# Row scatters that no longer wait for their landing, paced by the stage in whose background they run

### What does this kernel compute?

```
edge_index = jnp.stack([src, dst])
x = x + L0_gnn(layernorm(x), edge_index, ...)
x = x + L0_ffn(layernorm(x), ...)              # top half of the rows through gelu(x w1 + b1) w2 + b2
x = x + L1_gnn(layernorm(x), edge_index, edge_attr_256, ...)
#   q, k, v = x Wq + bq, x Wk + bk, x Wv + bv;  e = edge_attr_256 We
#   alpha = softmax over the edges of dst of q[dst] . (k[src] + e);  out = segment_sum(alpha (v[src] + e), dst) + x Ws + bs
x = x + L1_ffn(layernorm(x), ...)              # one of 32 experts for each row
x = x + L2_gnn(layernorm(x), edge_attr_20, ..., edge_index)
#   filt = silu(edge_attr_20 Wf1 + bf1) Wf2 + bf2;  agg = segment_sum(x[dst] filt, src)
...                                            # L2_ffn, L3_gnn, L3_ffn: no scatter of edge rows
```

### Which lines change?

The wait after every fourth scatter is taken out of the common function, so for both tables. The ring still holds the loads back: an item is loaded only when the scatters that last read its place in the ring have landed. The final wait for all landings in the projection stage (`finish`) stays. In three stages each group of four scatters ("four") is instead held back by the stage's own progress: in the place stage by the positions computed so far, in the L0 ffn stage by the activated halves, and in the projection stage by the query rows, whose stores are now issued between the fours and not behind them all. The norm stages, the L0 gnn stage and the stages that scatter `by_src` get no pace. The items of `by_dst` are dealt anew: 17, 2, 6, 2, 18, 2, and the last 5.

```diff
@@ L0 ffn stage
             def _(pool):
-                share.scatter(pool)
+                def pace(n):
+                    if n > 8:
+                        pool.wait_ge(act_done, (n - 8) * (GROUPS * 2 * MH) // share.fours())
+                share.scatter(pool, pace)
@@ RowScatter
-    def scatter(self, pool, j):
-        k, uses = self.ring(j)
+    def scatter(self, pool, j, pace=None, first=0):
+        k = self.ring(j)[0]
...
         for t in range(self.TILES_AN_ITEM):
             if t == self.TILES_AN_ITEM // 2 and j + 1 < self.items:
                 self.join(pool, j + 1)
+            if t % 4 == 0 and pace is not None:
+                pace(2 * (j - first) + t // 4)
...
-            if t % 4 == 3:
-                pool.wait_ge(self.scattered[k], (uses * self.TILES_AN_ITEM + t + 1) * 16)
@@ Share
-    def scatter(self, pool):
+    def scatter(self, pool, pace=None):
         for j in range(self.first, self.last):
-            self.rows.scatter(pool, j)
+            self.rows.scatter(pool, j, pace, self.first)
+
+    def fours(self):
+        return 2 * (self.last - self.first)
@@ place stage
-                for j in range(share.first, share.last):
-                    pool.wait_ge(placed, j + 1)
-                    share.rows.scatter(pool, j)
+                def pace(n):
+                    pool.wait_ge(placed, max(n // 2 + 1, n * G // share.fours() - 2))
+                pool.wait_ge(placed, 1)
+                share.scatter(pool, pace)
@@ projection stage
-                share.scatter(pool)
-                for a in range(TILES):
+                def send(a):
                     pool.wait_ge(bank_free, a * 4 + 1 + 8)
                     q_stored.count(nc.gpsimd.indirect_dma_start(out=q_table, ...))
+                sent = lambda n: max(n - 1, 0) * TILES // share.fours()
+                def pace(n):
+                    for a in range(sent(n - 1), sent(n)):
+                        send(a)
+                share.scatter(pool, pace)
+                for a in range(sent(share.fours() - 1), TILES):
+                    send(a)
                 share.finish(pool)
                 q_stored.wait(pool, TILES * 16)
@@ the deal of the items of by_dst
-norm "n0": dst_rows.share(1)      norm "n1": share(1)      l0_ffn_stage: share(20)      norm "n2": share(1)
+norm "n0": dst_rows.share(2)      norm "n1": share(2)      l0_ffn_stage: share(18)      norm "n2": share(2)
```

More of the change, by code:

```diff
@@ L3375, in gnn_ffn_kernel @@
                         normed_table = dram("normed_table", (NPAD, D))
-                        norm_stage(core, "n0", None, dst_rows.share(1), early, normed_table)
+                        norm_stage(core, "n0", None, dst_rows.share(2), early, normed_table)
                         l0_gnn_stage(core, xt, early, normed_table, dst_rows.share(6), base, count, ends, windows, local_rows)
@@ L3379, in gnn_ffn_kernel @@
                         early = L0FfnEarly(core, weights, *(a[f"L0_ffn_{k}"] for k in ("wr", "br", "w1", "b1", "w2", "b2")))
-                        norm_stage(core, "n1", xt, dst_rows.share(1), early)
-                        l0_ffn_stage(core, xt, early, dst_rows.share(20))
+                        norm_stage(core, "n1", xt, dst_rows.share(2), early)
+                        l0_ffn_stage(core, xt, early, dst_rows.share(18))
                     with ExitStack() as weights:
                         early = ProjectEarly(core, weights, [a[f"L1_gnn_W{k}"] for k in "qkvs"], [a[f"L1_gnn_b{k}"] for k in "qkvs"])
-                        norm_stage(core, "n2", xt, dst_rows.share(1), early)
+                        norm_stage(core, "n2", xt, dst_rows.share(2), early)
                         q_table, kv_table = dram("q_table", (NPAD + P, D)), dram("kv_table", (NPAD, 2 * D))
```

### What does the profiler show before the change?

The page is one execution under the profiler, slowest core; times in us unless marked ns, Lnnn a source line. Parts: engine busy times, 40 slices in busy tenths (PEclk is TensorE's granted clock), DMA queues, the critical chain, the costliest instruction groups (busy, mean ns, idle before and its releaser), DMA issues. The chain is left out here.

```text
span 5221.9 us, 75146 instructions
## 1 busy us (share of the span) xinstructions
PE 3685.7 (71%) x20734; PEld 2959.9 (57%) x20786; DVE 2899.1 (56%) x5915; ACT 1661.2 (32%) x3757; POOL 2619.2 (50%) x2597
## 2 busy tenths in 40 slices
PE   7882439474998898812703999937999857777178
PEld 6662337363777777702502888826777646666155
DVE  8782528053877888743105888933333455554553
ACT  5561112101332333300202666613333323333033
POOL 0045645546777777655456777740000057777400
PEclk6586659787999999955756999968999978888679
DMA  5044444446999999822404889831000037777300
GB/s 73 11 152 140 121 142 144 135 154 204 299 304 302 305 296 306 255 81 73 140 15 129 235 242 243 240 110 58 1 0 0 4 109 200 199 200 196 116 13 25
DMA packets 642023, 779.41 MB, mean 149 GB/s; under 512 B 149190, under 2 KB 562361, under 8 KB 638106
## 3 DMA queue, kind: packets, MB, share of 16 engines
q0 software_dynamic: 120624, 316.61, 20.3%
q1 hardware_dynamic: 354596, 286.40, 19.6%
q10 hardware_dynamic: 166630, 174.25, 11.3%
HBM read 509.08 MB, written 272.20 MB: 150 GB/s over the span
## 5 line engine op out<-in xcount | busy, mean ns | idle before, releaser
L2004 POOL DMA_INDIRECT a_far<-kv_table,a_index x416 | 491.6, 1182 | 161.8 <-issue 122.7
L1445 POOL DMA_INDIRECT by_dst<-dst_row,place x416 | 415.0, 998 | 285.7 <-issue 125.6
L2583 POOL DMA_INDIRECT fl_far<-x_table,fl_index x416 | 453.4, 1090 | 146.5 <-issue 126.9
L2317 POOL DMA_INDIRECT a_far<-src_table,a_index x416 | 447.4, 1075 | 132.3 <-issue 121.7
L2620 PE MATMUL ps<-fl_w,fl_hid 128*128 128x256 f32 x1664 | 399.4, 383 | 24.7 <-ACT ps L2692 24.0
L2038 PE MATMUL ps<-a_w,a_edge_t 128*128 128x256 f32 x1664 | 413.2, 393 | 0.0
L3288 POOL DMA_INDIRECT starts<-p_near,p_at x25 | 24.3, 974 | 707.5 <-DMA starts<-p_zero 692.4
L2620 PEld LDWEIGHTS ps<-fl_w,fl_hid 128*128 128x128 f32 x1664 | 309.7, 191 | 70.7 <-issue 31.8
L2038 PEld LDWEIGHTS ps<-a_w,a_edge_t 128*128 128x128 f32 x1664 | 313.2, 198 | 36.9
L2172 DVE TENSOR_TENSOR a_far<-ps,a_far 128x1024 f32<-128x1024 f32 x208 | 253.9, 1221 | 109.7 <-PE ps L2038 99.4
L1078 ACT ACTIVATE f_hid<-ps,f_bn 128x320 f32<-128x320 f32 x320 | 197.6, 617 | 327.2 <-PE ps L1032 327.2
(11 more groups left out here) (535 smaller groups left out, 9403.8 us busy)
## 6 DMA issues: line engine op xcount, KB each, us to landing
partial<-a_out ACTq DMA_DIRECT2D x208, 546.0 KB
a_edge<-by_dst SPq DMA_DIRECT2D x104, 516.0 KB, 7.1
partial_f<-fl_out ACTq DMA_DIRECT2D x26, 2056.0 KB, 12.1
dst_row<-in_edge_attr SPq DMA_DIRECT2D x52, 1024.0 KB, 5.8
xn_sb<-q_table SPq DMA_DIRECT2D x416, 128.0 KB
fl_keys<-key_rows SPq DMA_DIRECT2D x26, 1024.0 KB, 5.4
a_keys<-local_rows SPq DMA_DIRECT2D x104, 128.0 KB
xt<-partial SPq DMA_DIRECT2D x14, 512.0 KB, 4.8
```

What stands on the lines that cost most here:

```text
L1445: self.nc.gpsimd.indirect_dma_start(out=self.table, out_offset=bass.IndirectOffsetOnAxis(ap=self.place[:, n:n + 1], axis=0), in_=self.row[ ...
L2004: gathered[b % 4].count(nc.gpsimd.indirect_dma_start(out=far[:, b, u, :], out_offset=None, in_=kv_table, in_offset=bass.IndirectOffsetOnAx ...
L2317: gathered[b].count(nc.gpsimd.indirect_dma_start(out=far[:, b, u, :], out_offset=None, in_=src_table, in_offset=bass.IndirectOffsetOnAxis( ...
L2583: gathered[q * 4 + t // 4].count(nc.gpsimd.indirect_dma_start(out=far[:, q, t, :], out_offset=None, in_=table, in_offset=bass.IndirectOffs ...
```

### How long did it take before?

| what | value |
|---|---|
| time, median of 3 | 5210.6 us (5205.11 to 5223.6) |
| time of the profiled execution | 5223.74 us |
| its span | 5221.9 us |
| PE busy | 3685.7 us (71%) |
| DVE busy | 2899.1 us (56%) |
| ACT busy | 1661.2 us (32%) |
| POOL (GpSimd) busy | 2619.2 us (50%) |
| mean granted clock of PE, share of full speed | 0.817 |

### What happened to the run time?

New time over old: 0.9483, so faster.

The changed kernel takes 4948.82 us (median of 8 runs, 4937.44 to 4958.16) against 5221.63 us of the kernel before beside it (8 runs): a ratio of 0.9483, 95% interval 0.9469 to 0.9498, so 272.8 us less.

A forecast was written before the change was run, and what follows sets the result against it. The prediction took GpSimd's background scatters running past the end of their stage as the bound. Its stage terms, less the norms' growth, came to about 212 us off 5210.6: 5000 us, between 4965 and 5055 us 8 times in 10.

The forecast's parts named there:

- An item gets 4.8 us shorter for the wide rows: Items of eight scatters on GpSimd: without landing waits of 2.4 us per four, about 11.3 us instead of about 16.
- Scatters without waits may pile up, so that issuing stalls: GpSimd's DMA queue: issuing stalls at landing rate, stages' transfers queue behind, about 5225 us; slower by over 0.3%: chance 0.02.
- The expert stage, forecast at 22 us: Expert stage's 134 us with no other engine busy: about 22 us are landing waits that go.
- L0 ffn, forecast at 60 us: L0 ffn: 18 items at 11.3 us end inside the stage, so about 60 of 66 idle us go.
- Place stage, forecast at 73: Place stage: 17 items take 192 us beside others' 193; allowing overrun and hand-over, about 73 of 84 us go.
- the microseconds of overrun that were added for safety: Place stage: some microseconds of overrun, allowed for with the hand-over in taking only about 73 of 84 us.
- Norms, forecast at +12 us together: The three norms, with two items each, grow by about 12 us together, against the gains.
- L0 gnn: L0 gnn stage: six items, each 4.8 us shorter, give about 27 us.
- projection: Projection: one item less and query rows sent between fours; about 42 of 53 us go, last rows and landings remain.

### Why was the prediction too cautious?

**The main cause.** GpSimd issues eight indirect scatters for each item, and after every four it waited until they had landed. GpSimd alone set the end of the place stage, L0 gnn, L0 ffn, the projection and the expert stage, so most of this waiting stood on the path: GpSimd spent 350 us in it (253 for the wide rows, 97 for the narrow ones), and 273 us came off. With nothing but these two lines taken out of the kernel before, it took 4934.4 us against 5212.8 us; with them put back into the changed kernel, 5211.2 us. The pace by the stage's progress and the new deal of the items have no part in the gain.

**"An item gets 4.8 us shorter for the wide rows": right.** The 119.0 + 131.9 us of waits over 52 items went to nothing. In L0 gnn, where the scatters still come last, six items took 25.0 us less, 4.2 each. The place stage shows the step. Before the change, POOL around a wait (timeline: start, length, instruction, in brackets the idle time before it and its releaser):

```profile
444.69 0.97 POOL L1445 DMA_INDIRECT by_dst<-dst_row,place  x1 [0.30 <-issue]
448.18 0.20 POOL L1434 COPY dst_row<-keys_f 128x16 f32<-128x16 f32 x1 [2.51 <-DMA by_dst<-dst_row,place]
448.92 0.99 POOL L1445 DMA_INDIRECT by_dst<-dst_row,place  x1 [0.55 <-issue]
```

and after:

```profile
424.76 0.97 POOL L1452 DMA_INDIRECT by_dst<-dst_row,place  x1 [0.31 <-issue]
425.73 0.22 POOL L1439 COPY dst_row<-keys_f 128x16 f32<-128x16 f32 x1
426.91 0.99 POOL L1452 DMA_INDIRECT by_dst<-dst_row,place  x1 [0.96 <-DVEq L1845]
```

From the last scatter of a four to the next one it was 4.23 us and is now 2.15, of which 0.96 us is a wait for the positions.

The Trainium skill, "DMA: Bandwidth & Descriptors", section "Anatomy of one DMA — SWDGE (gpsimd) path", puts the fixed part of a DMA from GpSimd at about 2.0 us, most of it until the write is confirmed. This case's trace agrees in size: in the idle stretches GpSimd waited 1.94 us behind fours of 88-byte rows and 2.3 to 2.5 us behind fours of 1032-byte rows.

**"Scatters without waits may pile up, so that issuing stalls": it did not stall.** A scatter costs POOL 0.998 us before and 0.997 after, and the DMA engines' share rose only from 0.44 to 0.64 in the place stage. Even without pace, with the old deal, 20 items fit beside L0 ffn's own work. How long a scatter takes to land when nobody waits for it, the traces don't show.

**The expert stage, forecast at 22 us, gave 61.6: the term that failed.** The prediction was 61 us short in all, and 40 of them are here. It took the landing waits only within the 134 us in which no other engine worked. But the stage is a chain through GpSimd from its start: two items in the norm before, four more items, then the 25 stores of sorted rows on which the matmuls wait, then 16 items, then the 25 gathers. From the norm's start to the first of these stores it was 99.2 us and is 81.3; from there to the first gather 282.6 and is 238.8. A window in which an engine is alone shows that it is on the path; it doesn't show where it comes onto the path. With the waits put back for the narrow rows alone, the kernel took 5007.3 us, some 60 more, and these two stages 55.8 us more, so the waits are the cause of nearly all of it.

GpSimd's waits over the fourth norm and the expert stage (what, waited for, total us, times, longest), before:

```profile
POOL by_src L1445 <- DMA by_src<-src_row,place: 48.8, 18, 8.2
POOL src_row L1433 <- DMA by_src<-src_row,place: 32.2, 20, 4.6
POOL src_row L1433 <- DMA src_row_taken<-in_edge_attr: 22.3, 2, 15.4
```

and after:

```profile
POOL src_row L1438 <- DMA src_row_taken<-in_edge_attr: 45.5, 6, 12.5
```

With 3.9 us before the 25 stores and the 25 gathers, 84.9 us of landing waits went away. But waiting for loads of narrow rows grew from 22.3 to 45.5 us, 36.3 of them during the expert matmuls: the ring is two items deep, and by the code SyncE issues its loads there only between the row groups of the matmuls (no run changed that). What is left, 84.9 - 23.2 = 61.7 us, is close to the gain of 61.6.

Within the tail, from the end of the last matmul to the first gather, the term was too small as well: the prediction took out 22 us, the landing waits in its window were 29.8 us (15.6 + 12.2 + 2.0), and the tail fell from 137.8 to 103.3 us. Before, an item took 13.5 us (timeline of POOL; first scatters of two items in a row, with the second four and the join between them):

```profile
2647.99 0.98 POOL L1445 DMA_INDIRECT by_src<-src_row,place  x1 [0.29 <-issue]
...
2654.74 0.97 POOL L1445 DMA_INDIRECT by_src<-src_row,place  x1 [1.94 <-DMA by_src<-src_row,place]
...
2660.75 0.32 POOL L1433 COPY src_row<-src_row_taken 128x160 f32<-128x160 f32 x1 [1.21 <-DMA by_src<-src_row,place]
...
2661.49 0.98 POOL L1445 DMA_INDIRECT by_src<-src_row,place  x1 [0.29 <-issue]
```

and after the change 10.5 us, with scatters 1.27 us apart and no wait:

```profile
2380.10 0.98 POOL L1452 DMA_INDIRECT by_src<-src_row,place  x1 [0.16 <-POOL src_row L1439]
...
2390.63 0.98 POOL L1452 DMA_INDIRECT by_src<-src_row,place  x1 [0.17 <-POOL src_row L1439]
```

Ten items at 3 us make 30 of the 34.5 us, and two scatters fewer fell into the tail (77 against 79).

**L0 ffn, forecast at 60 us, gave 75.** The prediction's window of 66 us began at 984 us, but the last DVE instruction of the stage starts at 969.2 us. A window over the whole idle stretch of the kernel before shows the 80 us that could go. Of these 78.6 went, and the longer norm took 3.4 back:

```profile
970.00:1050.00 80.00, 0.00 (x0) 0.00 (x0) 0.03 (x1) 0.00 (x0) 39.47 (x45) 0.51 0.45 145
```

**Place stage, forecast at 73, gave 79.7.** The reasoning held; the microseconds of overrun that were added for safety didn't come.

**Norms, forecast at +12 us together, cost about 13.** A second item lengthens them. From the norm's start to the first gather or matmul of the next stage it was 32.5, 21.4 and 21.8 us and is 39.3, 24.8 and 24.7. Windows of the changed kernel over the three norms:

```profile
441.00:481.00 40.00, 0.00 (x0) 0.00 (x0) 19.67 (x79) 1.51 (x2) 16.16 (x19) 0.50 0.71 201
623.00:648.00 25.00, 8.40 (x50) 7.57 (x50) 18.86 (x77) 9.48 (x27) 16.07 (x18) 0.64 0.71 215
877.00:901.00 24.00, 8.36 (x50) 7.09 (x50) 18.71 (x77) 9.17 (x27) 16.06 (x18) 0.67 0.65 200
```

This is also why the kernel with nothing but the waits taken out is faster than the whole change. With one item in each norm these three stretches take 28.7, 22.1 and 22.2 us, 15.8 less; the projection, with an item more, costs 6.6 us of that back. Without pace, the new deal took 4943.9 us and the old one 4934.4.

**L0 gnn and projection: right.** For L0 gnn 27 us was forecast; from its last gather to the next norm the stage got 25 us shorter (103.3 to 78.4). For the projection 42 us was forecast; from its first matmul to its end it got 44.9 us shorter (141.2 to 96.3), and the longer norm before it took 2.9 back.

**What stays open.** TensorE's granted clock in the expert matmuls was 0.75 in the trace of the kernel before and 0.84 in that of the changed one, and PE was busy there for 95.6 and 86.1 us with the same instructions. The idle time of PE just before them was 64.9 and 52.6 us, but its length doesn't settle it: with the narrow rows' waits put back it was 65.9 us, and PE was busy for 88.5. No run tells what sets this clock. GpSimd never waited there for a result of the matmuls themselves; they bear on the stage's end at most through the loads that SyncE issues between them. The narrow rows' waits explain 55.8 of the 61.6 us; whether the clock, through these loads, is the other 6 isn't shown.

### What carries over to other kernels?

A wait for a landing between transfers that don't depend on each other costs its latency each time on the engine that issues them, and it can go where a ring of buffers already guards the reuse and one wait at the end guards the readers. When an engine sets the end of a stage, follow its chain back to where it comes onto the path, and price the wait over that whole chain and for every caller of the helper that is changed, not over the window in which the engine is alone. Ask also what it will wait for next: here 23 of 85 us came back as waits for loads. First take out the wait alone: here the pace and the new deal that came with it added nothing, and the deal cost some 10 us, as the norms lost more than the projection won.

### What was not expected of the hardware?

GpSimd issued scatters at its own rate of one each 1.27 to 1.3 us, up to 20 items in one stage, without a sign of being held up: the mean scatter took 0.998 us with the waits and 0.997 without. Rows of 88 bytes and of 1032 bytes cost GpSimd the same 0.97 us a scatter. The loads of rows share the DMA engines with them, and still the engines' share stayed at 0.60 in L0 ffn with 20 items.
